# The softmax normalisation on VectorE goes between the two row maxima of a step's fourth tile, and the last small operations share one PSUM bank

## The chip, the core and the metric
The kernel runs on one core of a Trainium2 chip. The metric is the device time of one execution in microseconds. TensorE is called PE here, VectorE DVE, ScalarE ACT, GpSimd POOL; L854 is line 854 of the kernel before.

## What is computed
A transformer block without causal mask. Cross attention of 4 x 256 queries (the layer-normalised x) against 4 x 512 keys and values (the same context tensor), 16 heads of 8, then a mixture of 8 experts (top 2) and a shared expert.

```python
energy = einsum('nqhd,nkhd->nhqk', layernorm(x), ctx);  energy = where(mask == 0, -1e20, energy)
attn = softmax(energy / sqrt(8), axis=3)
x = x + einsum('nhqk,nkhd->nqhd', attn, ctx).reshape(...) @ W_out.T + b_out
t = layernorm(x);  scores = softmax(t @ gate_w.T);  top 2 of scores + gate_bias choose the experts
x = x + sum_e combine[:, e] * mlp(t, w1[e], w2[e], w3[e]) + mlp(t, sw1, sw2, sw3)   # mlp: (silu(t w1) * (t w3)) w2
```

## The kernel before, in words
The attention runs in 16 steps n (4 batches b of 4 head groups g, n = 4b + g), each in 4 passes u over 128 keys. A first sweep gives the row maxima of the scores, which the second sweep folds into the exponent. The first sweep runs LOOK = 7 tiles ahead of the second. A tile is 128 queries of two head pairs and is done in two halves ("units", c = 0 and 1). For each, PE writes 128x512 scores into a PSUM bank (max_scores, L1154), and DVE adds the mask and takes the row maximum in one instruction (row_max, L854), followed by a read of its accumulator into rmax (also L854), which raises max_taken.

In pass u of step n, PE issues in this order: at u = 3 the transpose of the last step's result (transpose_out, L1233); the two max units of tile 4n + u + 7, each followed by half of the pass's scores (L1195); the mask products (L1209); small operations of place "a"; at u = 0 and 1 the product of exponentials and values of the step before (values, L1224); small operations of place "b". ACT takes the exponential of each pass (L523). DVE issues the two row maxima of the pass, at u = 3 then normalize(n - 1) (L858: a reciprocal into rsum, L863, and a product into o_nat, L867), then what small operations need of it.

The small operations ("misc") are turn (transposes of the queries, L1098, at u = 3), shift (transposes of the row maxima's parts, L1106, at u = 1), oT (L1110, u = 0), wout (L1116, u = 1), xT (L1120, u = 0), gate (L1126, u = 3) and cwT (L1130). The PSUM banks of the max units and the small operations are settled ahead of time: in PE's order, places are numbered and take banks 7, 4, 5 in turn (RING, L198; MISC is 7, MAXB is 4). home[op] is an operation's bank and earlier[op] its previous user there. PE waits for the reader of earlier[op] before it writes (taken, L1076; L1085 and L1149). At step 15 every operation has MISC.

PE also waits for on_ok, which normalize raises, ahead of the values product of u = 0 (L1221) and of oT (L1108). GpSimd splits the maxima of step n + 1 into three bf16 parts (shift_parts, L678) once the row max of u = 0 has been read. At the start of step 15, PE waits for the readers of the last users of banks 4 and 5 (L1294, L1295) and issues h1(0), the first product of the experts, into these banks (through L1239).

Of the kernel before, what the change touches and what calls it, by code (L numbers as in the profile page):

```python
# [34 lines left out]
STEPS = B * GROUPS  # L35
KT = SK // P
# [20 lines left out]
CG = 2  # L57
# [17 lines left out]
LOOK = 7  # L75
TILES = KT * STEPS
# [34 lines left out]
def build(nc, x, ctxT, ctx, mask, maskT, wo, bo, gateT, gbias, ffn, cst, idb, outT, comb):  # L111
    with ExitStack() as st:
# [81 lines left out]
        MAXB, PVB, MISC = 4, 6, 7  # L194
# [2 lines left out]

        RING = [MISC, MAXB, MAXB + 1]  # L198

        def sooner(n, u):  # L200

            return False

        def units(n, u):

            first = CG * (KT * n + u + LOOK)
            mine = range(first + sooner(n, u - 1), first + CG + sooner(n, u))
            return [[r for r in mine if r < CG * TILES and (r < first + CG) == now] for now in (True, False)]

        def max_bank(n, w, c):  # L210

            tile = KT * n + w
            if tile < LOOK:
                return (2 if tile % 2 else MAXB) + c
            return home["max", CG * tile + c]
# [58 lines left out]
        def misc_ops(n, u, place):  # L274
            b, g = divmod(n, GROUPS)
            at = (g, u, place)
            ops = []
            if (u, place) == (1 if n else 2, "b") and n + 1 < STEPS:
                ops.append(("shift", n + 1))
            if b + 1 < B:  # L280
                ops += {(1, 3, "b"): [("turn", 2 * b + 2)], (3, 3, "a"): [("turn", 2 * b + 3)]}.get(at, [])
            if b:
                ops += {(1, 0, "a"): [("oT", b - 1)], (1, 1, "a"): [("wout", b - 1)], (2, 0, "b"): [("xT", b - 1)],
                        (2, 3, "a"): [("gate", b - 1)]}.get(at, [])
            if (n, u, place) == CWT0:
                ops.append(("cwT", 0))
            return ops
# [7 lines left out]
        TURN_AT = 3  # L295
# [14 lines left out]
        def settle(op, bank):  # L310
            home[op], earlier[op], holder[bank] = bank, holder[bank], op
# [3 lines left out]
        places = 0  # L315
        for n in range(STEPS):
            for u in range(KT):
                own, ahead = units(n, u)
                ahead = [("max", r) for r in ahead]
                for op in [("max", r) for r in own] + misc_ops(n, u, "a") + ahead + misc_ops(n, u, "b"):  # L320
                    settle(op, RING[places % len(RING)] if n < STEPS - 1 else MISC)
                    places += 1
        for op in misc_all[-5:]:
            settle(op, MISC)
# [473 lines left out]
        def _(dve):  # L798
# [33 lines left out]
            def masks_turned(b):  # L832
                dve.wait_ge(mt_in, 16 * (b + 1))
                if b >= 2:
                    dve.wait_ge(scored, KT * GROUPS * (b - 1))
                    dve.wait_ge(ms_in, 32 * (b - 1))
                V.tensor_scalar(mask_t[b % 2][:], mask_ti[:], 0.0, MASKED, ALU.is_equal, ALU.mult).then_inc(mt_ok, 1)

            def row_max(n, w, groups=range(CG)):
                b = n // GROUPS  # L840
                i, t = divmod(w, QT)
                tile = KT * n + w
                if n >= 2 and w == 0 and groups[0] == 0:
                    dve.wait_ge(sp_ok, n - 1)
                if w == 0 and n % GROUPS == 0 and b and groups[0] == 0:
                    dve.wait_ge(mask_ok, b)
                if n == 0 and groups[0] == 0:
                    dve.wait_ge(mask0_ok, t + 1)
                for c in groups:
                    dve.wait_ge(max_scored, CG * (GH * n + w) + c + 1)  # L850
                    if 0 < tile <= LOOK:
                        dve.wait_ge(max_taken, CG * (GH * n + w - 1) + c + 1)
                    col = GH * t + CG * i + c
                    V.tensor_tensor_reduce(out=junk[:, (CG * tile + c) % 3, :], in0=ps[:, max_bank(n, w, c), :], in1=mask_b[:, QT * b + t, :],  # L854
                                           scale=1.0, scalar=LOWEST, op0=ALU.add, op1=ALU.max,
                                           accum_out=rmax[:, n % 2, col:col + 1]).then_inc(max_taken, 1)

            def normalize(n):  # L858

                b, g = divmod(n, GROUPS)  # L860
                dve.wait_ge(pvt_ok, n + 1)
                o = ps[:, PVB, SQ:2 * SQ].rearrange("p (t j d) -> p t j d", t=QT, j=GH)
                V.reciprocal(rsum[:], o[:, :, :, SUM_ROW]).then_inc(rsum_ok, 1)  # L863
                dve.wait_ge(rsum_ok, n + 1)
                if g == 0 and b:
                    dve.wait_ge(misc_written, misc_at["oT", b - 1] + 1)
                V.tensor_tensor(o_nat[:, :, GH * g:GH * (g + 1), :], o[:, :, :, 0:DH],  # L867
                                rsum[:].unsqueeze(3).broadcast_to([P, QT, GH, DH]), ALU.mult).then_inc(on_ok, 1)
# [12 lines left out]
            def misc_use(what, i):  # L881
                if what == "wout":
                    residual(i)
                    stats(1, i)
                if what == "gate":
                    gate_copy(i)
# [89 lines left out]
            for n in range(STEPS):  # L976
                b, g = divmod(n, GROUPS)
                for u in range(KT):
                    if KT * n + u + LOOK < TILES:
                        row_max(*divmod(KT * n + u + LOOK, KT))  # L980
                    if u == TURN_AT and n:
                        normalize(n - 1)
                    for op in misc_ops(n, u, "a"):
                        misc_use(*op)
                    for op in misc_ops(n, u, "b"):
                        misc_use(*op)
                    if (n, u) in TURNED_AT:
                        masks_turned(TURNED_AT.index((n, u)) + 1)
                    if (n, u) in MASKS_AT:
                        masks(MASKS_AT.index((n, u)) + 1)  # L990
                    if (g, u) == (0, 0) and b + 1 < B:
                        stats(0, b + 1)
                    if (n, u) == ROUTE0:
                        route_scores(0)
                    if (n, u) == RANKS0[0]:
                        route_bias(0)
                    if (n, u) == RANKS0[1]:
                        route_ranks(0)
                    if (n, u) == RANKS0[2]:
                        route_weights(0)  # L1000
# [25 lines left out]
            c = slice(SQ * (B - 1), SQ * B)  # L1026
# [42 lines left out]
        def _(pe):  # L1069
# [6 lines left out]
            def taken(op):  # L1076

                if op:
                    what, i = op
                    pe.wait_ge(READ[what], i + 1)  # L1080
                    if op == ("xT", B - 1):
                        pe.wait_ge(xl_ok, B)
# [76 lines left out]
            def max_unit(r):  # L1159
                tile, c = divmod(r, CG)  # L1160
                max_scores(*divmod(tile, KT), [c])
# [129 lines left out]
            for n in range(STEPS):  # L1291
                for u in range(KT):
                    if (n, u) == (STEPS - 1, 0):
                        taken(holder[MAXB])  # L1294
                        taken(holder[MAXB + 1])  # L1295
                        h1(0)
                    if u == TURN_AT and n:
                        transpose_out(n - 1)
                    scores_free(n, u)
                    if (n, u) == (0, 0):  # L1300
                        for c in range(CG):
                            scores(n, u, c)
                        masked(n, u)
                    if n == 0 and u < TURN_AT:
                        fill(3)
                    own, ahead = units(n, u)
                    for c in range(CG):
                        if c < len(own):
                            max_unit(own[c])
                        if (n, u) != (0, 0):  # L1310
                            scores(n, u, 1 - c)
                    if (n, u) != (0, 0):
                        masked(n, u)
                    if (n, u) == (0, TURN_AT):
                        fill(3)
                    for op in misc_ops(n, u, "a"):
                        misc_op(*op)
                    for r in ahead:
                        max_unit(r)
                    if u in VALUES_AT and n:  # L1320
                        values(n - 1, VALUES_AT[u])
                    for op in misc_ops(n, u, "b"):
                        misc_op(*op)
# [102 lines left out]
```

## Time and profile before

| | us |
|---|---|
| runs of the kernel before (3) | 216.06, 216.21, 216.73; median 216.21 |
| profiled execution | 216.2 |
| its span, first to last instruction | 214.4 |
| granted clock of PE, mean over the span | 0.998 of full speed |
| attention, steady part (32.8 to 122.7) | 89.9, PE busy 86.5, DVE 78.7, ACT 75.2, POOL 64.3 |

The profile is of one execution. PE rows are matmuls, PEld rows their weight loads, which run beside them. A wait in brackets is idle time of that engine ahead of the instruction, with the engine whose result ended it; "issue" is idle time for which the trace shows no release. The end of a matmul is modelled, so for PE the start of the weight load behind a wait is the sharpest mark.

### The profile page before, as it was taken

Reading aid. Unit: us, or ns where it says so; the run is one execution under the profiler, and the core shown is the slowest. Engines: PE = TensorE matmul, PEld = TensorE weight load, DVE = VectorE, ACT = ScalarE, POOL = GpSimd, SP = SyncE. Lnnn points to the kernel's source line nnn. Section 1 sums busy time; section 2 is a strip of 40 time slices with the busy share of each in tenths; the row PEclk is TensorE's granted clock in tenths of the full one; section 3 lists DMA queues with packets and bytes.
Section 4 is the critical chain, followed back from the end, with each engine's and each line's share of the span. In section 5 each row is a group of like instructions: output and inputs, shape, how many; then the busy total and the mean of one; then the engine's idle time right before and its main releaser. Section 6 shows DMA issues by size and latency. Waiting matters only on the chain.

```text
span 214.4 us, 5607 instructions
## 1 busy us (share of the span) xinstructions
PE 198.8 (93%) x2166; PEld 126.7 (59%) x2166; DVE 163.9 (76%) x420; ACT 145.4 (68%) x181; POOL 130.5 (61%) x219
## 2 busy tenths in 40 slices
PE   1899899999999999999999999999989999999992
PEld 0564445454545555555444545787768888888871
DVE  4999988988798888987889701589976648667673
ACT  4773778888688887887887758568545454655541
POOL 6067897888798877927317600685804756577640
PEclk9999999999999999999999999999999999999999
DMA  6845994534018520040000004211005411322003
GB/s 166 255 98 100 295 333 141 174 80 171 3 42 224 100 83 3 3 122 6 3 0 3 0 6 137 84 66 35 2 6 148 170 50 42 139 78 62 0 0 98
DMA packets 14858, 18.91 MB, mean 88 GB/s; under 512 B 1456, under 2 KB 9456, under 8 KB 14832
## 3 DMA queue, kind: packets, MB, share of 16 engines
q1 hardware_dynamic: 14224, 18.17, 29.3%
q10 hardware_dynamic: 608, 0.39, 0.7%
q8 instruction: 17, 0.28, 0.5%
q14 instruction: 9, 0.07, 0.1%
HBM read 14.59 MB, written 0.56 MB: 71 GB/s over the span
## 4 chain that ended last, share of the span: by engine, by line
PE 62%; DVE 22%; issue 5%; ACT 4%; POOL 4%; DMA 2%; POOLq 0%; DVEq 0%; ACTq 0%
PE ps L1239 28%; DVE junk L854 14%; PE ps L1224 14%; PE ps L1154 6%; PE ps L1195 3%; PE ps L1209 3%; PE ps L1106 2%; DMA vN<-in_ctx 2%; DVE g_p L1018 1%; PE ps L1116 1%; DVE prob L1013 1%; DVE k_st L1018 1%; POOL xhat L621 1%; PE ps L1110 1%; POOL v_st L707 1%
## 5 line engine op out<-in xcount | busy, mean ns | idle before, releaser
L854 DVE CUSTOM_DVE_ANT_0 junk<-ps,mask_b 128x512 bf16<-128x512 f32 x128 | 81.6, 686 | 11.3 <-PE ps L1154 11.2
L523 ACT ACTIVATE prob<-ps 128x1024 f32<-128x1024 f32 x64 | 65.5, 1026 | 18.6 <-PE ps L1209 17.0
L786 POOL TENSOR_TENSOR prob<-prob 128x512 f32<-128x512 f32 x32 | 43.5, 1380 | 39.8 <-ACT prob L541 30.1
L1154 PE MATMUL ps<-k_st,q_st 51*64 51x512 bf16 x256 | 41.5, 391 | 2.6 <-DVE rmax L854 0.8
L1239 PE MATMUL ps<-xn_p,w_p 128*128 128x512 f32 x168 | 42.8, 398 | 0.3 <-issue 0.3
L1195 PE MATMUL ps<-q_st,k_st 51*64 51x256 bf16 x512 | 40.9, 277 | 0.0
L1239 PEld LDWEIGHTS ps<-xn_p,w_p 128*128 128x128 f32 x168 | 30.8, 188 | 7.3 <-issue 0.8
L1224 PE MATMUL ps<-prob,v_st 128*32 128x256 f32 x512 | 34.1, 385 | 1.1 <-DVE o_nat L867 0.9
L541 ACT ACTIVATE prob<-ps 128x1024 f32<-128x1024 f32 x17 | 17.5, 1029 | 16.6 <-PE ps L1239 14.7
L1154 PEld LDWEIGHTS ps<-k_st,q_st 51*64 51x64 bf16 x256 | 13.6, 104 | 20.0 <-issue 9.8
L1209 PE MATMUL ps<-mask_t,identb 64*64 64x512 bf16 x128 | 24.8, 378 | 0.0
L1209 PE MATMUL ps<-mask_s,identb 64*64 64x512 bf16 x128 | 24.6, 377 | 0.0
L1224 PEld LDWEIGHTS ps<-prob,v_st 128*32 128x32 f32 x512 | 13.6, 109 | 15.4 <-issue 7.0
L690 POOL CAST q_wide<-rmax 128x8 bf16<-128x8 f32 x16 | 5.6, 351 | 19.1 <-DVE rmax L854 19.1
L1195 PEld LDWEIGHTS ps<-q_st,k_st 51*64 51x64 bf16 x512 | 15.9, 105 | 1.7 <-issue 1.5
L1013 DVE TENSOR_TENSOR ps<-prob,ps 128x1024 f32<-128x1024 f32 x11 | 13.5, 1227 | 3.1 <-POOL prob L786 2.7
L1264 PE MATMUL ps<-identb 128*128 128x256 bf16 x48 | 8.8, 323 | 4.7 <-DMA identb<-in_idb 4.7
L1209 PEld LDWEIGHTS ps<-mask_s,identb 64*64 64x64 bf16 x128 | 12.5, 106 | 0.0
L1209 PEld LDWEIGHTS ps<-mask_t,identb 64*64 64x64 bf16 x128 | 12.2, 106 | 0.0
L1239 PE MATMUL ps<-xn_p,k_st 128*128 128x512 f32 x48 | 12.1, 395 | 0.0
L1239 PE MATMUL ps<-k_st,w_p 128*128 128x512 f32 x42 | 11.2, 402 | 0.8 <-DVE k_st L1018 0.8
L1018 DVE TENSOR_TENSOR k_st<-ps,k_st 128x1024 fp32r<-128x1024 f32 x5 | 6.1, 1225 | 6.9 <-ACT k_st L548 6.9
(139 smaller groups left out, 335.8 us busy)
## 6 DMA issues: line engine op xcount, KB each, us to landing
prob<-comb_dram SPq DMA_DIRECT2D x16, 256.0 KB, 3.3
w_raw<-in_ffn SPq DMA_DIRECT2D x9, 384.0 KB, 4.1
k_st<-k_part SPq DMA_DIRECT2D x36, 64.0 KB
mask_i<-in_mask SPq DMA_DIRECT2D x4, 512.0 KB, 5.5
mask_ti<-in_maskT SPq DMA_DIRECT2D x4, 512.0 KB, 5.8
mask_s<-mask_t SPq DMA_DIRECT2D x8, 128.0 KB, 3.0
vN<-in_ctx SPq DMA_DIRECT2D x1, 768.0 KB, 8.2
kT<-in_ctxT SPq DMA_DIRECT2D x1, 512.0 KB, 8.7
```

The source lines that it names most:

```text
L523: nc.scalar.activation(prob[n % 2][:, u].rearrange("p j q -> p (j q)"), ps[:, bank:bank + 2, :].rearrange("p a q -> p (a q)"), ACT.Exp, sc ...
L541: nc.scalar.activation(sil[v % 2], ps[:, H1(v):H1(v) + MT, :].rearrange("p m t -> p (m t)"), ACT.Silu).then_inc(sil_ok, 1)
L786: G.tensor_tensor(own, own, cb[k % 3], ALU.mult).then_inc(scaled_ok, 1)
L854: V.tensor_tensor_reduce(out=junk[:, (CG * tile + c) % 3, :], in0=ps[:, max_bank(n, w, c), :], in1=mask_b[:, QT * b + t, :], scale=1.0, sc ...
L1013: V.tensor_tensor(product(v), sil[v % 2], ps[:, bank:bank + MT, :].rearrange("p m t -> p (m t)"), ALU.mult).then_inc(gat_ok, 1)
L1018: V.tensor_tensor(g_p[v % 2][1].rearrange("p m t -> p (m t)"), product(v), g_p[v % 2][0].bitcast(F32).rearrange("p m t -> p (m t)"), ALU.s ...
L1154: ins = T.matmul(ps[half:half + RG, max_bank(n, w, c), :], rows(q_st, b, c)[:, 2 * g + i, P * t + half:P * t + half + RG], rows(k_st, b, c ...
L1195: T.matmul(ps[half:half + RG, 2 * (u % 2) + c, SQ * i:SQ * (i + 1)], rows(k_st, b, c)[:, 2 * g + i, P * u + half:P * u + half + RG], rows( ...
L1209: ins = T.matmul(ps[half:half + RG, 2 * (u % 2) + c, :].rearrange("p (i q) -> p i q", i=2), identb[RG * c:RG * (c + 1), 0, RG * c:RG * (c ...
L1224: ins = T.matmul(ps[32 * j:32 * j + 32, PVB, 0:SQ], v_st[:, n % GROUPS, u, j, :], prob[n % 2][:, u, j, :], start=(u == 0), stop=(u == KT - 1),
L1239: ins = T.matmul(ps[:, bank, :], lhs[a], rhs[b], start=start and k == 0, stop=stop and k == 2, skip_group_check=True)
L1264: T.matmul(ps[:, PVB, 0:2 * P], identb[:, 0, :], identb[:].rearrange("p a b -> p (a b)"), start=True, stop=True)
```

## The change
Three edits. On DVE, the two row maxima of a pass are issued as two calls, and at u = 3 normalize(n - 1) is issued between them. In the plan of banks, an operation takes a ring bank wherever its pass still has max units, and MISC where it has none. Passes without max units begin at (n, u) = (14, 1), so shift 15 and gate 2 of step 14 get bank 7 instead of 4 and 5, and cwT 0 comes behind gate 2. The helper sooner, which always returned False, goes, and with it the list of units issued "ahead", which was always empty; PE's order of instructions stays.

```diff
-        def sooner(n, u):
-
-            return False
-
         def units(n, u):
 
             first = CG * (KT * n + u + LOOK)
-            mine = range(first + sooner(n, u - 1), first + CG + sooner(n, u))
-            return [[r for r in mine if r < CG * TILES and (r < first + CG) == now] for now in (True, False)]
+            return range(min(first, CG * TILES), min(first + CG, CG * TILES))
...
-                own, ahead = units(n, u)
-                ahead = [("max", r) for r in ahead]
-                for op in [("max", r) for r in own] + misc_ops(n, u, "a") + ahead + misc_ops(n, u, "b"):
-                    settle(op, RING[places % len(RING)] if n < STEPS - 1 else MISC)
+                own = [("max", r) for r in units(n, u)]
+                for op in own + misc_ops(n, u, "a") + misc_ops(n, u, "b"):
+                    settle(op, RING[places % len(RING)] if own else MISC)
...
-                    if KT * n + u + LOOK < TILES:
-                        row_max(*divmod(KT * n + u + LOOK, KT))
-                    if u == TURN_AT and n:
-                        normalize(n - 1)
+                    for c in range(CG):
+                        if KT * n + u + LOOK < TILES:
+                            row_max(*divmod(KT * n + u + LOOK, KT), [c])
+                        if (u, c) == (TURN_AT, 0) and n:
+                            normalize(n - 1)
...
-                    own, ahead = units(n, u)
+                    own = units(n, u)
                     for c in range(CG):
-                        if c < len(own):
+                        if own:
                             max_unit(own[c])
...
-                    for r in ahead:
-                        max_unit(r)
```

## Rows read from the trace of the kernel before

**Rows 1.** The page, part 1: busy us, share of the span, instructions.
```profile
PE 198.8 (93%) x2166; PEld 126.7 (59%) x2166; DVE 163.9 (76%) x420; ACT 145.4 (68%) x181; POOL 130.5 (61%) x219
```
**Rows 2.** Waits: who waited for whom, us in total, times, longest.
```profile
PEld ps L1154 <- DVE rmax L854: 6.2, 19, 0.7
...
PE ps L1110 <- DVE o_nat L867: 1.4, 3, 0.5
...
PE ps L1224 <- DVE o_nat L867: 0.9, 2, 0.5
```
**Rows 3.** Chain that ended last, step 3: start us, us, what.
```profile
43.57 0.69 DVE junk L854
...
46.16 0.30 PE ps L1154
...
50.27 0.69 DVE junk L854
```
**Rows 4.** Timeline, step 3 (turn): start, us, instruction, idle before and releaser.
```profile
45.41 0.69 DVE L854 CUSTOM_DVE_ANT_0 junk<-ps,mask_b 128x512 bf16<-128x512 f32 x1
...
46.02 0.08 DVE L854 DVE_READ_ACCUMULATOR2_ANT rmax<- 128x1 f32 x1
46.02 0.20 DVE L863 RECIPROCAL rsum<-ps 128x8 f32<-128x8 f32 x1
...
46.15 0.11 PEld L1154 LDWEIGHTS ps<-k_st,q_st 51*64 51x64 bf16 x2 [0.38 <-DVE rmax L854]
...
46.40 0.68 DVE L854 CUSTOM_DVE_ANT_0 junk<-ps,mask_b 128x512 bf16<-128x512 f32 x1
...
46.71 0.59 PEld L1224 LDWEIGHTS ps<-prob,v_st 128*32 128x32 f32 x16 [0.31 <-issue]
...
47.00 0.69 DVE L854 CUSTOM_DVE_ANT_0 junk<-ps,mask_b 128x512 bf16<-128x512 f32 x1
...
49.82 0.40 PE L1154 MATMUL ps<-k_st,q_st 51*64 51x512 bf16 x2
```
**Rows 5.** Timeline, VectorE behind the normalisation in step 6 (gate).
```profile
67.76 0.17 DVE L878 COPY lg<-ps 128x16 f32<-128x16 f32 x1
67.84 0.68 DVE L854 CUSTOM_DVE_ANT_0 junk<-ps,mask_b 128x512 bf16<-128x512 f32 x1
```
**Rows 6.** Timeline, step 8 and the oT behind it.
```profile
79.56 0.69 DVE L854 CUSTOM_DVE_ANT_0 junk<-ps,mask_b 128x512 bf16<-128x512 f32 x1
...
81.02 0.23 DVE L867 TENSOR_TENSOR o_nat<-ps,rsum 128x64 f32<-128x64 f32 x1
...
81.36 0.20 PEld L1110 LDWEIGHTS ps<-cs,o_nat 128*128 128x128 f32 x2 [0.80 <-DVE rmax L854]
```
**Rows 7.** Timeline, behind step 2: values and the next shift.
```profile
40.01 1.07 PE L1224 MATMUL ps<-prob,v_st 128*32 128x256 f32 x16 [0.45 <-DVE o_nat L867]
...
42.41 0.24 POOL L696 TENSOR_TENSOR q_wide<-s_rest,q_wide 128x8 bf16<-128x8 f32 x1
...
42.79 0.23 PEld L1106 LDWEIGHTS ps<-identb,q_wide 128*128 128x128 bf16 x4 [0.41 <-issue]
```
**Rows 8.** Timeline, values at the start of step 14.
```profile
117.05 1.07 PE L1224 MATMUL ps<-prob,v_st 128*32 128x256 f32 x16 [0.45 <-DVE o_nat L867]
```
**Rows 9.** Timeline, step 14 up to the first expert product.
```profile
118.52 0.37 ACT L486 COPY xn<-ps 128x256 f32<-128x256 f32 x1 [0.84 <-PE ps L1120]
...
119.22 0.25 POOL L696 TENSOR_TENSOR q_wide<-s_rest,q_wide 128x8 bf16<-128x8 f32 x1
...
119.98 0.23 PEld L1106 LDWEIGHTS ps<-identb,q_wide 128*128 128x128 bf16 x4 [0.41 <-issue]
...
121.82 0.61 PE L1126 MATMUL ps<-gate_sb,xn 128*128 128x8 f32 x4
...
122.47 0.17 DVE L878 COPY lg<-ps 128x16 f32<-128x16 f32 x1 [0.28 <-PE ps L1126]
122.71 1.23 PEld L1239 LDWEIGHTS ps<-xn_p,w_p 128*128 128x128 f32 x6 [0.38 <-issue]
```

## The prediction

> **What bounds the kernel now.** I read the busy shares first. PE stands at 93%, but PE is pipelined here and waits inside that figure, so the share only says where to look [rows 1]. The list of waits says which waits of PE the change can touch. It aims at the waits for o_nat, the output of the normalisation: three at L1110 and two at L1224, together 2.3 us. Beside them stands the other thing PE waits for from VectorE, the row maxima: 19 weight loads at L1154, 6.2 us [rows 2]. The chain of work that ended last then shows what one step of the attention loop costs. In step 3 it runs from the first row max of its pass u = 2 (43.57) through four row maxima on VectorE to PE's L1154 at 46.16, and from there on PE alone until the next step's row max at 50.27: 6.70 us, of which some 2.6 us belong to VectorE and 4.1 us to PE, in series [rows 3]. So neither engine has slack in this loop. VectorE hands over to PE once a step, at one point, and whatever moves that point moves the whole step. The question is which instruction is at that point in which step.
>
> **The hand-over.** It is set by the bank ring. L198 and L321 give banks 7, 4, 5 in turn to every row-max unit and small operation, so each unit waits for the reader of the one three places back (L321 with L1149). I call the four row maxima of u = 2 and 3 a, b, c, d, and those of the next step's u = 0 e, f. Walking the ring through the 13 steps whose normalisation is moved (n = 1 to 13; in 14 and 15 no row maxima are left at u = 3) gives three kinds:
> - A "turn" or "gate" stands at u = 3 (n = 1, 3, 5, 6, 7, 9, 10, 11: eight steps). The ring then runs b, c, d, turn, e, f, and f waits for d.
> - n = 4, 8, 12: nothing at u = 3, then e, f, oT. The oT transpose waits for d by its bank, and for o_nat by its data.
> - n = 2 and 13: nothing at u = 3 and no oT. Only the values product waits, for o_nat.
>
> The trace bears out the first kind: in step 3 the accumulator read of d ends at 46.02 + 0.08 = 46.10 and the load of f starts at 46.15 [rows 4].
>
> **Part 1, the normalisation between c and d.** Nothing is added or removed on VectorE. Two instructions swap places with one row max. The pair costs 0.38 us of its queue: the reciprocal starts at 46.02, the next row max at 46.40 [rows 4]. One row max costs 0.61 (45.41 to 46.02) [rows 4]. So d ends 0.38 later and o_nat 0.61 earlier. The transpose that feeds the normalisation has long been issued: PE queues it ahead of c and d. e starts at the same time as before. No DMA is issued by either instruction, and the GpSimd casts that read the maxima wait for f, not for d.
>
> *Eight turn/gate steps.* f on PE starts at 46.15 + 0.38 = 46.53. Queued behind f on PE are half of the scores, the masks, values, u = 1, the shift and the next a, all in the series part of the loop. VectorE's own f is not later: it starts now at 47.00, and with PE's matmul at 46.54 plus the 0.45 from a unit's first matmul to its row max (49.82 to 50.27) it could start at 46.99 [rows 3, 4]. On the other side nothing is won, since values starts 0.56 behind f's load (46.15 to 46.71) with only the usual issue gap ahead of it, so it doesn't wait for o_nat here [rows 4]. Cost 8 x 0.38 = **+3.04**. In gate steps a copy of 0.17 stands behind the pair (67.76) and the next row max starts at 67.84 instead of 67.76 [rows 5]. The copy stays behind d, so 0.38 holds there too. The bound above is 0.46 (0.38 and those 0.08) if it does not; the bound below is 0, if some slack in PE's part swallows it. I take 0.38, as PE waits for none of its other inputs between f and a.
>
> *Three oT steps.* o_nat ends at 81.25 and the oT load starts at 81.36 [rows 6]. After the change o_nat is there 0.61 earlier, but the bank is free only when d has been read: c starts at 79.56, so d at 79.56 + 0.61 + 0.38 = 80.55, read at 81.16 + 0.08 = 81.24. With the 0.05 from the read to the load (as 46.10 to 46.15) the load starts at 81.29 [rows 4, 6]. The old wait for data becomes a wait for the bank. Gain 3 x 0.07 = **-0.21**, between 0 and that.
>
> *Two free steps.* In step 2 the values product waits 0.45 for o_nat, until 40.01 [rows 7]. With o_nat 0.61 earlier the whole wait goes. What is late next is the shift of that pass: its GpSimd parts are ready at 42.41 + 0.24 = 42.65 and hang on f's row max, which doesn't move. PE loads it at 42.79 now and would reach it at 42.34, so with the 0.05 of a hand-over it starts at 42.70, and 0.09 of the 0.45 is left [rows 4, 7]. At n = 13 the same wait of 0.45 goes [rows 8]. There the parts are ready at 119.22 + 0.25 = 119.47 and PE would reach the shift at 119.98 - 0.45 = 119.53, so all of it passes [rows 9]. Gain 0.09 + 0.45 = **-0.54**, at least 0 and at most 0.90.
>
> **Part 2, the banks.** The ring walk changes for three operations only. Before, shift 15 sat in bank 4 and gate 2 in bank 5, the two that the first expert product h1(0) overwrites, so L1294 and L1295 made PE wait for the gate's copy by VectorE. The gate matmuls end at 121.82 + 0.61 = 122.43, the copy runs 122.47 to 122.64, h1(0) loads at 122.71 [rows 9]. After it, h1(0) waits only for row maxima read 4 us earlier, and VectorE's copy is off PE's path. its load could start at 122.43: **-0.28**, at least 0.07 (load idle 0.38 against the 0.31 that PE shows as issue ahead of such a load) [rows 4, 9]. The new waits are covered: shift 15 waits for the xT copy, done at 118.52 + 0.37 = 118.89, a microsecond before its load at 119.98; gate 2 waits for the shift's copy and cwT for the gate's copy, each over half a step ahead [rows 9]. If that cover were gone, it would cost one such copy, 0.37.
> The Trainium skill (Perfetto Trace Analysis, Optimizing Tensor Performance, Matmuls) says that independent matmul groups should rotate through different banks, so that the copy-out of one runs beside the next. It speaks against one bank for these three. By it the sum would be about 0.37 higher; the copies' times above say that nothing is near enough to wait.
>
> **Sum.** +3.04 - 0.21 - 0.54 - 0.28 = +2.01 us. The profiled execution took 216.2 us with a span of 214.4, and the median of the runs is 216.21, so no correction: 216.2 + 2.0 = **218.2 us**. All terms are on the chain until h1(0). What follows hangs on PE and its own products, so it moves as a block.
>
> **Rivals.**
> - *The old waits go and none replaces them.* Three and two waits of 0.45 us and the 0.28 of h1(0): 216.2 - 2.53 = 213.7. For it: the five waits are the only ones named o_nat [rows 2]. Against: the ring puts d in front of f. It needs d's lateness to be free. Chance 0.04. The Trainium skill (Perfetto Trace Analysis, Optimization Strategy) advises just this step, to find an engine's gaps and make the dependency that ends them start sooner; by it the time would be near this one.
> - *PE's part has slack.* The eight delays are swallowed between f and the next a, by a wait that now hides behind "issue". Only the gains stay: 216.2 - 1.03 = 215.2, faster. It decides from 0.38 us of slack in that part. Against: the same gaps of 0.31 and 0.41 stand behind each product in every step. Chance 0.08.
> - *Half is swallowed*, 0.19 a step: 216.2 + 1.52 - 1.03 = 216.7. Chance 0.08.
> - *The delays come in full and the gains don't*, since what PE wins after n = 2 and 13 and ahead of h1(0) is caught by the next wait (exponentials, shift, VectorE's routing): 216.2 + 3.0 = 219.2. Chance 0.12.
> - *Forecast*, 218.2, with its own range 217.6 to 218.9: down by the larger gain of the free steps (0.36) and a delay swallowed once or so, up by missing gains of the oT steps, h1(0) and n = 13. Chance 0.68.
>
> **Numbers.** A measurement here can tell about 0.3% (0.65 us) from no change. Faster by more than that: the first two, 0.12. Within: 0.09. Slower: 0.79. The range holds the forecast and the case without gains, and reaches down to a third of the delays swallowed: 217.0 to 219.3.
>
> **What would show it.** In the changed profile: the wait of L1154's loads for row maxima grows by about 3 us; the 6.70 us from a to a in step 3 becomes 7.08; the pass from a in step 2 to a in step 3 gets shorter by some 0.1; oT's loads wait for the row max and no longer for o_nat; nothing waits for o_nat; h1(0) follows the gate matmuls without a gap. The prediction is wrong if the step with a turn stays at 6.70 although f is late, or if f is not late.

## The result and the profile after

| | before | changed |
|---|---|---|
| median of 4 runs each | 216.15 us | 218.48 us (218.38 to 219.03) |
| ratio, 95% interval | | 1.0104 (1.0087 to 1.012) |
| profiled execution, span | 216.2, 214.4 | 218.48, 216.7 |

The change made the kernel 1.0% slower. The forecast was 218.2 us with a range of 217.0 to 219.3. Lines of the changed kernel are 5 to 7 lower: L848 is the row max, L857 and L861 the normalisation, L1093 turn, L1101 shift, L1105 oT, L1121 gate, L1149 the max units, L1219 values, L1228 the transpose ahead of the normalisation, L1234 the expert products.

The page, part 1, has the same instructions and nearly the same work; it answers to [rows 1]:
```profile
PE 199.2 (92%) x2166; PEld 126.9 (59%) x2166; DVE 163.7 (76%) x420; ACT 146.2 (67%) x181; POOL 132.0 (61%) x219
```
The waits of the changed kernel (us in total, times, longest), beside [rows 2]:
```profile
PEld ps L1149 <- DVE rmax L848: 9.1, 19, 0.8
...
PE ps L1149 <- DVE rmax L848: 4.5, 10, 0.5
PE ps L1105 <- DVE rmax L848: 1.1, 3, 0.4
PE ps L1101 <- POOL q_wide L690: 1.1, 3, 0.5
...
PE ps L1219 <- ACT prob L517: 0.2, 1, 0.2
```
Every wait for o_nat is gone, which was 2.3 us. The loads of the max units wait 2.9 us more for the row maxima (6.2 to 9.1), the three oT have changed from o_nat to the row max, and the shift waits for GpSimd's parts, three times.

The timeline of step 3 in the changed kernel, beside [rows 4]:
```profile
45.63 0.69 DVE L848 CUSTOM_DVE_ANT_0 junk<-ps,mask_b 128x512 bf16<-128x512 f32 x1
...
46.24 0.08 DVE L848 DVE_READ_ACCUMULATOR2_ANT rmax<- 128x1 f32 x1
46.24 0.20 DVE L857 RECIPROCAL rsum<-ps 128x8 f32<-128x8 f32 x1
...
46.48 0.23 DVE L861 TENSOR_TENSOR o_nat<-ps,rsum 128x64 f32<-128x64 f32 x1
46.62 0.68 DVE L848 CUSTOM_DVE_ANT_0 junk<-ps,mask_b 128x512 bf16<-128x512 f32 x1
...
47.23 0.08 DVE L848 DVE_READ_ACCUMULATOR2_ANT rmax<- 128x1 f32 x1
...
47.36 0.10 PEld L1149 LDWEIGHTS ps<-k_st,q_st 51*64 51x64 bf16 x2 [0.75 <-DVE rmax L848]
```
c starts at 45.63, the pair at 46.24, d at 46.62. d is read at 47.23 + 0.08 = 47.31, and f loads 0.05 later. The idle ahead of that load is 0.75 where it was 0.38. The chain of the changed kernel shows what that does to the step, beside [rows 3]:
```profile
44.41 0.69 DVE junk L848
...
46.33 0.13 DVE rsum L857
...
46.48 0.23 DVE o_nat L861
46.71 0.60 DVE junk L848
...
47.37 0.30 PE ps L1149
...
51.48 0.69 DVE junk L848
```
From a to a it is 51.48 - 44.41 = 7.07 us, against 6.70. The normalisation now stands in the chain, between two row maxima.

The starts of the transposes at u = 3 (L1233 before, L1228 after) cut both timelines into steps. Those that begin steps 3 and 4, before and after:
```profile
43.90 0.44 PE L1233 MATMUL ps<-cs,pv_sb 128*128 128x128 f32 x2
...
50.60 0.44 PE L1233 MATMUL ps<-cs,pv_sb 128*128 128x128 f32 x2
```
```profile
44.74 0.44 PE L1228 MATMUL ps<-cs,pv_sb 128*128 128x128 f32 x2
...
51.81 0.44 PE L1228 MATMUL ps<-cs,pv_sb 128*128 128x128 f32 x2
```
Each number below is the distance to the next one, before and after:

| step | before | after | difference |
|---|---|---|---|
| 1 / 3 / 6 / 7 / 10 / 11 (turn or gate) | 6.70 | 7.07 | +0.37 each |
| 5 / 9 | 7.07 | 7.44 / 7.45 | +0.37 / +0.38 |
| 4 / 8 / 12 (oT) | 7.59 / 7.60 / 7.59 | 7.53 | -0.06 / -0.07 / -0.06 |
| 2 (free) | 6.61 | 6.62 | +0.01 |
| 13 (free) | 6.56 | 6.21 | -0.35 |
| 14 (h1(0)) | 7.33 | 6.88 | -0.45 |

These sum to +2.97 - 0.19 - 0.34 - 0.45 = +1.99 us. Two parts lie outside. The first transpose stands at 31.05 where it was at 30.59, +0.46, ahead of anything that the change touches. What follows the last transpose takes 82.12 us (134.58 to 216.7) where it took 82.27, -0.15. Together: +2.30, the difference of the spans.

The two places where a gain was smaller than the old wait, and the one where it was larger, in the timeline of the changed kernel (step 3's shift, step 14's shift, the gate and h1(0)):
```profile
43.27 0.23 POOL L690 TENSOR_TENSOR q_wide<-s_rest,q_wide 128x8 bf16<-128x8 f32 x1
...
43.62 0.24 PEld L1101 LDWEIGHTS ps<-identb,q_wide 128*128 128x128 bf16 x4 [0.92 <-DVE rmax L848]
43.65 0.38 PE L1101 MATMUL ps<-identb,q_wide 128*128 128x128 bf16 x4 [0.47 <-POOL q_wide L690]
...
122.49 0.26 POOL L690 TENSOR_TENSOR q_wide<-s_rest,q_wide 128x8 bf16<-128x8 f32 x1
...
122.86 0.24 PEld L1101 LDWEIGHTS ps<-identb,q_wide 128*128 128x128 bf16 x4 [0.56 <-issue]
...
124.71 0.61 PE L1121 MATMUL ps<-gate_sb,xn 128*128 128x8 f32 x4
125.15 1.00 PEld L1234 LDWEIGHTS ps<-xn_p,w_p 128*128 128x128 f32 x5
...
125.38 0.17 DVE L872 COPY lg<-ps 128x16 f32<-128x16 f32 x1
```
Both shifts now start 0.11 to 0.12 us behind the end of GpSimd's last part (43.50 to 43.62, 122.75 to 122.86), so GpSimd bounds them. The load at 43.62 has the row maximum as its releaser, but the matmul behind it names GpSimd's q_wide. And h1(0) loads 0.44 us behind the gate's first matmul, ahead of VectorE's copy, where it was 0.89 us, behind the copy [rows 9].

### The profile page after: what moved, and what is told of

It reads as the page before. It is cut to its first block, busy times and chain, and to the rows that moved or that the text cites. A ratio compares the mean times of both kernels' runs of the same rounds, so it can differ in the third digit from the quotient of the medians.

```text
span 216.7 us, 5607 instructions
## 1 busy us (share of the span) xinstructions
PE 199.2 (92%) x2166; PEld 126.9 (59%) x2166; DVE 163.7 (76%) x420; ACT 146.2 (67%) x181; POOL 132.0 (61%) x219
## 4 chain that ended last, share of the span: by engine, by line
PE 60%; DVE 24%; issue 4%; POOL 4%; ACT 4%; DMA 2%; POOLq 0%; DVEq 0%; ACTq 0%
PE ps L1234 28%; DVE junk L848 15%; PE ps L1219 13%; PE ps L1149 6%; PE ps L1204 3%; PE ps L1190 3%; PE ps L1101 2%; DMA vN<-in_ctx 2%; DVE g_p L1013 1%; DVE o_nat L861 1%; PE ps L1111 1%; DVE prob L1008 1%; DVE k_st L1013 1%; POOL xhat L615 1%; PE ps L1105 1%
## 5 line engine op out<-in xcount | busy, mean ns | idle before, releaser
L848 DVE CUSTOM_DVE_ANT_0 junk<-ps,mask_b 128x512 bf16<-128x512 f32 x128 | 81.8, 686 | 13.8 <-PE ps L1149 13.7
L780 POOL TENSOR_TENSOR prob<-prob 128x512 f32<-128x512 f32 x32 | 44.6, 1414 | 37.7 <-ACT prob L535 27.4
L1149 PE MATMUL ps<-k_st,q_st 51*64 51x512 bf16 x256 | 41.6, 391 | 5.5 <-DVE rmax L848 4.5
L1234 PE MATMUL ps<-xn_p,w_p 128*128 128x512 f32 x168 | 42.8, 398 | 0.0
L1234 PEld LDWEIGHTS ps<-xn_p,w_p 128*128 128x128 f32 x168 | 30.8, 188 | 6.9 <-issue 0.4
L1219 PE MATMUL ps<-prob,v_st 128*32 128x256 f32 x512 | 34.1, 385 | 0.2 <-ACT prob L517 0.2
L1149 PEld LDWEIGHTS ps<-k_st,q_st 51*64 51x64 bf16 x256 | 13.6, 104 | 23.1 <-issue 9.9
L1219 PEld LDWEIGHTS ps<-prob,v_st 128*32 128x32 f32 x512 | 13.4, 109 | 14.5 <-issue 7.3
L1234 PE MATMUL ps<-xn_p,k_st 128*128 128x512 f32 x48 | 12.1, 395 | 0.0
L1234 PE MATMUL ps<-k_st,w_p 128*128 128x512 f32 x42 | 11.1, 400 | 0.8 <-DVE k_st L1013 0.8
L454 ACT COPY q_st<-ps 128x512 bf16<-128x512 bf16 x16 | 9.4, 586 | 2.9 <-PE ps L1101 2.8
```

The source lines that it names most:

```text
L454: nc.scalar.copy(q_st[b][:, 2 * g:2 * g + 2, :].rearrange("p r q -> p (r q)"), ps[:, home["shift", n], 0:SQ].bitcast(BF16)).then_inc(shift ...
L780: G.tensor_tensor(own, own, cb[k % 3], ALU.mult).then_inc(scaled_ok, 1)
L1149: ins = T.matmul(ps[half:half + RG, max_bank(n, w, c), :], rows(q_st, b, c)[:, 2 * g + i, P * t + half:P * t + half + RG], rows(k_st, b, c ...
L1219: ins = T.matmul(ps[32 * j:32 * j + 32, PVB, 0:SQ], v_st[:, n % GROUPS, u, j, :], prob[n % 2][:, u, j, :], start=(u == 0), stop=(u == KT - 1),
L1234: ins = T.matmul(ps[:, bank, :], lhs[a], rhs[b], start=start and k == 0, stop=stop and k == 2, skip_group_check=True)
```

## The experiments

The theory: a step is VectorE's work up to the read of one row maximum, then PE's work. In eight steps that row maximum is d, so whatever stands ahead of d costs its full time. The rivals: the loss comes with moving or splitting the normalisation as such; VectorE's load counts, not the place; PE's part has slack. In all of them, "before" is the kernel before, run on the same chip.

**Only the eight steps.**
```diff
-                    if KT * n + u + LOOK < TILES:
-                        row_max(*divmod(KT * n + u + LOOK, KT))
-                    if u == TURN_AT and n:
-                        normalize(n - 1)
+                    for c in range(CG):
+                        if KT * n + u + LOOK < TILES:
+                            row_max(*divmod(KT * n + u + LOOK, KT), [c])
+                        if u == TURN_AT and n and c == (0 if n in (1, 3, 5, 6, 7, 9, 10, 11) else 1):
+                            normalize(n - 1)
```


> The swap is made only in the eight steps with a turn or gate at u = 3 (n = 1, 3, 5, 6, 7, 9, 10, 11), banks as before. Theory (the ring puts d in front of f): each of the eight steps is 0.38 us longer, 216.15 + 3.0 = 219.2, and nothing is won. Rival (the loss comes with splitting or moving the normalisation as such, in every step alike): 8/13 of the loss of the whole change, 217.6 to 217.9. Rival (the 0.46 us that the changed kernel's profile shows ahead of step 1 belong to the change): 219.6, and the first turn's transposes take 1.0 us instead of 0.6 here too.

219.23 us against 216.12, ratio 1.0133 (1.0105 to 1.0161). In its profile the eight steps take 7.07 to 7.08 and 7.45, all others what they take before (6.61, 7.59 three times, 6.57, 7.33). The loss sits in these eight steps alone, and it is the whole of 3.0 us. (The profiled execution took 220.03 us, since its part ahead of the first transpose was 1.0 us longer as well; more on that below.) The rival of a loss in every step falls, and so does slack in PE's part.

**Only the banks.**
```diff
-                    settle(op, RING[places % len(RING)] if n < STEPS - 1 else MISC)
+                    settle(op, RING[places % len(RING)] if own else MISC)
```


> Only the bank plan is changed, the normalisation stays behind both row maxima. Theory: from the gate's first matmul to h1(0)'s falls from 0.92 us to 0.47, nothing else moves: 215.7. By the prediction's own 0.28: 215.9. Rival (it depends on PE having come earlier through the swap): 216.15, unchanged. Rival (one bank makes shift 15, gate 2 or cwT wait for the copy ahead of it): 216.2 or more.

215.64 us against 216.12, ratio 0.9977 (0.9961 to 0.9992). This part is a gain by itself and doesn't hang on the swap. Step 14 takes 6.89 instead of 7.33, all other steps are as before within 0.01. Its timeline:
```profile
121.86 0.61 PE L1126 MATMUL ps<-gate_sb,xn 128*128 128x8 f32 x4
122.30 0.77 PEld L1239 LDWEIGHTS ps<-xn_p,w_p 128*128 128x128 f32 x4
...
122.51 0.17 DVE L878 COPY lg<-ps 128x16 f32<-128x16 f32 x1 [0.27 <-PE ps L1126]
```

**Only the swap**, in all 13 steps, with the banks as before.
```diff
+                    for c in range(CG):
+                        if KT * n + u + LOOK < TILES:
+                            row_max(*divmod(KT * n + u + LOOK, KT), [c])
+                        if u == TURN_AT and n and c == (0 if True else 1):
+                            normalize(n - 1)
```


> The swap in all 13 steps, banks as before. Theory: eight times 0.38, less 0.2 for the oT steps and 0.35 behind step 13, and h1(0) now waits for a gate copy that VectorE reaches late, behind its routing: 0.45 to 0.6 more than the whole change, 218.9 to 219.1. If the bank plan is worth nothing by itself: 218.5 as the whole change.

218.53 us against 216.12, ratio 1.01 (1.0077 to 1.0123). That is 0.4 us under what was expected, and as fast as the whole change. The medians don't show the 0.45 of the banks; its profile does, and has an offset beside it: step 14 does take 7.34 against 6.88, but the first transpose stands at 30.44 and not 31.05. The steps between differ by 0.42 (103.95 against 103.53 from the first to the last transpose), the starts by 0.61 the other way. The worry about VectorE's routing was over-sized: h1(0) loads 0.91 behind the gate's first matmul, against 0.89 before.

**Only the five steps in which f doesn't wait for d, with the banks.**
```diff
...
+                        if u == TURN_AT and n and c == (0 if n in (2, 4, 8, 12, 13) else 1):
+                            normalize(n - 1)
...
+                    settle(op, RING[places % len(RING)] if own else MISC)
```


> The swap only where f does not wait for d (n = 2, 4, 8, 12, 13), with the bank plan. Theory: 216.15 - 0.2 (three oT steps) - 0.35 (step 13) - 0.45 (h1(0)) = 215.15, faster than both kernels. Rival (splitting costs in every step): above 216. Rival (0.46 us ahead of step 1 belong to the changed code): 215.6.

215.27 us against 216.12, ratio 0.9952 (0.9933 to 0.9971). This version beats both kernels: it keeps the gains (oT steps 7.52 to 7.53, step 13 6.19, step 14 6.89) and leaves the eight steps at 6.70 and some 7.1. Steps 5 and 9 take 7.12 and 7.10 against 7.07. Over the banks alone (215.64 us) the intervals of the ratios overlap, so the medians don't tell the two apart. The profiles do: from the first to the last transpose it takes 100.60 us, and 101.09 with the banks alone.

**The changed kernel once more.** No edit.

> The changed kernel once more, to settle the 0.46 us that its profile showed ahead of step 1 (the first turn's transposes took 1.01 us, not 0.61). If the start varies from execution to execution and is no part of the change: the median falls towards 216.1 + 2.0 = 218.1, with profiles of either kind, and the first transpose behind step 0 stands at 30.4 to 31.1 as in the other kernels. If it belongs to the changed code: 218.5 again and 31.05 again.

218.62 us against 216.17, ratio 1.0107 (1.0084 to 1.0131); its runs reach from 217.96 to 219.2. From the first to the last transpose its profile has the same 103.53 us as the first one. The start is 30.88, with 1.01 us again for the first turn. Neither expectation is met cleanly: the median didn't fall, and the start isn't 31.05 either. The kernels that have the same instructions up to there are compared further below.

**The normalisation ahead of c.**
```diff
-                    if KT * n + u + LOOK < TILES:
-                        row_max(*divmod(KT * n + u + LOOK, KT))
                     if u == TURN_AT and n:
                         normalize(n - 1)
+                    if KT * n + u + LOOK < TILES:
+                        row_max(*divmod(KT * n + u + LOOK, KT))
```
The banks are as in the changed kernel.

> The normalisation stands ahead of both row maxima of the fourth tile, with the bank plan. o_nat is ready 0.6 us earlier than in the changed kernel, d ends at the same time as there. Theory (only d's end counts): a step with a turn or gate takes 7.07 us as in the changed kernel, an oT step 7.53, the total is within 0.3 us of the changed kernel's. Rival (what counts is how early o_nat is ready): 0.3 us or more faster. Rival (c, now late too, holds up e): each of the eight steps 0.1 to 0.3 longer, 219.5 to 221.

218.50 us against 216.17, ratio 1.0107 (1.0083 to 1.0131), the changed kernel's time. The eight steps take 7.07 to 7.08 and 7.44 to 7.45, the oT steps 7.52 to 7.53. Its timeline in step 3:
```profile
45.12 0.20 DVE L863 RECIPROCAL rsum<-ps 128x8 f32<-128x8 f32 x1
...
46.71 0.08 DVE L854 DVE_READ_ACCUMULATOR2_ANT rmax<- 128x1 f32 x1
...
46.85 0.11 PEld L1154 LDWEIGHTS ps<-k_st,q_st 51*64 51x64 bf16 x2 [0.37 <-DVE rmax L854]
```
The normalisation starts a row max earlier (45.12, with a at 43.89), d is read at 46.79 and f loads 0.06 later. In these steps, whether it stands ahead of c or between c and d makes no difference. c is late too, and e follows it in the ring, but that does not lengthen the steps. Step 13 takes 6.41 us, against 6.21 in the changed kernel; the cause of that is open.

**More VectorE work between c and d.** The normalisation stays behind both row maxima, the banks are as before. In the eight steps, two more small instructions come between c and d.
```diff
+            def pad():
+                ...
+                V.tensor_copy(idle_out[:, 0:k], cs[:, 0:k]).then_inc(idle_ok, 1)
+                dve.wait_ge(idle_ok, pads[0])
+                V.tensor_tensor(idle_out[:, k:], cs[:, 0:k * DH], cs[:, 0:k * DH], ALU.mult).then_inc(idle_ok, 1)
...
+                        if u == TURN_AT and c == 1 and n:
+                            normalize(n - 1)
+                        if u == TURN_AT and c == 0 and n in (1, 3, 5, 6, 7, 9, 10, 11):
+                            pad()
```


> The normalisation stays behind both row maxima and the banks are as before. In the eight steps with a turn or gate, VectorE gets two more small instructions of the normalisation's size (a copy of 8 elements and a product of 64 from constants, results unused) between c and d. Theory: d is late by their time, some 0.3 to 0.4 us, and each of the eight steps is longer by all of it: 218.5 to 219.5, although the normalisation itself hasn't moved ahead of anything. Rival (the loss comes from where the normalisation is read): under 216.7.

225.27 us against 216.17, ratio 1.0419 (1.0396 to 1.0442): much more than expected. The eight steps take 7.04 to 10.26 us.

**The same work behind d.** As above with `c == 1` for pad().

> The same two instructions in the same eight steps, but behind d and the normalisation. VectorE has exactly the work of the kernel with them between c and d. Theory (VectorE's load doesn't count, only what stands ahead of d): within 0.3 us of before, 216.1 to 216.4. Rival (VectorE's throughput in the step counts): 218.5 to 219.5 like the other.

221.27 us against 216.17, ratio 1.0228 (1.0205 to 1.0251). The place is worth 4 us of the 9.1, but this one isn't free either, so as a test of place alone it isn't clean. The copy does not cost what it was meant to. The rows of the two instructions in the kernel with them between, grouped by line (durations are minimum, median, maximum in ns):
```profile
L879 DVE COPY idle_out<-cs x8: 167/636/1808, 32.3 to 110.2; 128x8 f32<-128x8 f32 x8
L882 DVE TENSOR_TENSOR idle_out<-cs x8: 224/226/255, 33.8 to 111.1; 128x64 f32<-128x64 f32 x8
```
A copy of 8 elements per partition took from 0.17 to 1.81 us. So the test was made again with two other instructions:

**Two small reductions in place of the copy and the product, between c and d, and behind d.**
```diff
-                V.tensor_copy(idle_out[:, 0:k], cs[:, 0:k]).then_inc(idle_ok, 1)
+                V.tensor_reduce(idle_out[:, 0:k], cs[:, 0:2 * k].rearrange("p (a b) -> p a b", b=2), AX.X, ALU.max).then_inc(idle_ok, 1)
...
-                V.tensor_tensor(idle_out[:, k:], cs[:, 0:k * DH], cs[:, 0:k * DH], ALU.mult).then_inc(idle_ok, 1)
+                V.tensor_reduce(idle_out[:, k:2 * k], cs[:, 0:k * DH].rearrange("p (a b) -> p a b", b=DH), AX.X, ALU.max).then_inc(idle_ok, 1)
```


> As the run with two more instructions between c and d in the eight steps, but with two small reductions (8 results from 16 and from 64 elements of a constant) in place of the copy and the product, since the copy took up to 1.85 us beside GpSimd's work. Theory: their pair costs VectorE's queue 0.38 to 0.5 us, each of the eight steps is longer by the same, 219.2 to 220.2. Rival (VectorE's added work as such, or its place doesn't matter): the same time as the kernel with them behind d.

> The same two reductions behind d and the normalisation. Theory: the load of f follows the read of d 0.05 us later as before and the steps stay at 6.70; what is late now is e, f and the next step's two, each by 0.4 us and with about that much to spare: 216.1 to 217.0. Rival: 219.2 to 220.2 like the kernel with them between.

Between: 218.38 us against 216.41, ratio 1.0094 (1.0077 to 1.011). Behind: 216.42 against 216.41, ratio 1.0009 (0.9998 to 1.002). The timeline of step 3, first with the pair between:
```profile
45.79 0.17 DVE L879 TENSOR_REDUCE idle_out<-cs 128x8 f32<-128x16 f32 x1
...
45.99 0.22 DVE L882 TENSOR_REDUCE idle_out<-cs 128x8 f32<-128x64 f32 x1
46.12 0.68 DVE L856 CUSTOM_DVE_ANT_0 junk<-ps,mask_b 128x512 bf16<-128x512 f32 x1
46.73 0.08 DVE L856 DVE_READ_ACCUMULATOR2_ANT rmax<- 128x1 f32 x1
...
46.87 0.11 PEld L1172 LDWEIGHTS ps<-k_st,q_st 51*64 51x64 bf16 x2 [0.71 <-DVE rmax L856]
```
and with the pair behind:
```profile
46.33 0.08 DVE L856 DVE_READ_ACCUMULATOR2_ANT rmax<- 128x1 f32 x1
...
46.46 0.11 PEld L1172 LDWEIGHTS ps<-k_st,q_st 51*64 51x64 bf16 x2 [0.38 <-DVE rmax L856]
...
46.70 0.16 DVE L879 TENSOR_REDUCE idle_out<-cs 128x8 f32<-128x16 f32 x1
```
The pair costs VectorE's queue 0.33 us (45.79 to 46.12), and each of the eight steps with it between takes 7.03 or 7.40, 0.33 more. The same instructions behind d leave f where it was: six of the eight steps stay at 6.70 and 7.07. The other two (6.94 in step 1, 7.03 in step 6, against 6.70) show that the place behind d isn't without a limit. In step 1 the next shift is late:
```profile
36.12 0.23 POOL L698 TENSOR_TENSOR q_wide<-s_rest,q_wide 128x8 bf16<-128x8 f32 x1
...
36.47 0.24 PEld L1124 LDWEIGHTS ps<-identb,q_wide 128*128 128x128 bf16 x4 [0.64 <-DVE rmax L856]
```
It starts 0.12 us behind the end of GpSimd's last part (36.35), and these parts are made from the row maximum of f, which the pair delays.

The two kernels have the same instructions and differ in their place alone. From the first to the last transpose they take 104.20 and 102.13 us, 2.07 apart, and their medians are 1.96 apart. This settles the theory for the turn and gate steps: same engine, same work, same steps, and the place decides whether the pair costs 0.33 us or, in six of eight, nothing.

Their distances to the kernel before need more care. What follows the last transpose took 81.7 us in all four kernels with added instructions, and 82.0 to 82.3 in the eight others. So it is a coincidence that the kernel with the pair behind d takes the time of before: it loses 0.6 us in steps 1 and 6 and wins 0.6 in the expert part. In the same way the one with the pair between loses 8 x 0.33 = 2.6 in its steps, wins 0.6, and shows 2.0, under the expected 219.2 to 220.2; the pair was also cheaper than the 0.38 to 0.5 allowed for. Why the expert part is shorter in these four is open.

## Why the prediction was right, and where it was off

The time, 218.48 against 218.2, is inside the range, and the sign and the mechanism of the large term are as forecast. That the sum fits so closely is luck in part: two terms were mis-sized, by 0.20 and 0.17 us, in opposite directions. Step by step:

- *Eight turn or gate steps, +3.04.* Right in place, mechanism and size: +2.97 measured, 0.37 to 0.38 in each. Shown by the kernel with these eight alone, by the one with the normalisation ahead of c, and by the reductions in the two places.
- *The "slack" and "half" rivals.* Both fall: with the eight alone, the whole 3.0 us arrives.
- *Three oT steps, -0.21.* Right: -0.19. PE's wait for o_nat has become one for d, which the waits name.
- *Two free steps, -0.54.* Mis-sized, -0.34 measured. The term took 0.05 us from the end of GpSimd's last part to the shift's load, which is what it takes from VectorE's accumulator read to a load. From GpSimd it takes 0.11 to 0.12 here. So step 2 had almost nothing left to win (+0.01 for -0.09), and step 13 gave 0.35 for 0.45: there the prediction had the parts ready 0.06 ahead of PE and saw no limit; a hand-over of 0.11 explains half of the missing 0.10, and the rest is open. That the shift is what is late next was right.
- *The banks, -0.28.* Mis-sized: -0.45. The term let h1(0) start at the end of the gate's matmuls as the trace prints it (121.82 + 0.61). These ends are modelled; with nothing to wait for, the next load starts 0.44 us behind the first of them. The start of an earlier row of the same kind would have been the sharper mark. The Trainium skill (Perfetto Trace Analysis, Optimizing Tensor Performance, Matmuls) has groups rotate through banks. The measurement went the other way here: the banks-only kernel moves two more operations (shift 15 and gate 2) into the bank of their neighbours and is faster, 0.9977. Where each copy is done long before the next group, rotation has nothing to hide, and here it put a late copy in front of h1(0).
- *The rival "the old waits go and none replaces them"*, 213.7. The old waits did go. What replaced them was the wait for d.
- *All terms lie before h1(0), what follows moves as a block.* Nearly: -0.15 us behind it. One instruction of VectorE in the expert part, the same in both chains, was shorter; before and after:
```profile
154.14 2.12 DVE k_st L1018
```
```profile
156.60 1.97 DVE k_st L1013
```
That fits the 0.15; why it was shorter is open.

- *Not in the prediction: the start.* The profile of the changed kernel has 0.46 us more ahead of the first transpose, so the two sums, 2.01 forecast and 1.99 measured in the steps, agree better than the totals (218.2 and 218.48).

**What stays open.** Whether that 0.46 belongs to the changed kernel. Here are the first turn's transposes in it and in the kernel with only the swap, whose instructions and waits are the same up to step 14:
```profile
9.42 1.01 PE L1093 MATMUL ps<-identb,q_wide 128*128 128x128 bf16 x8 [0.18 <-DVE q_wide L958]
```
```profile
9.26 0.61 PE L1099 MATMUL ps<-identb,q_wide 128*128 128x128 bf16 x8 [0.59 <-DVE q_wide L964]
```
The granted clock of this stretch is 1.00 in both, so it is not the granted clock. The profiles show 0.61 us for these eight in seven kernels, 0.73, 0.88 and 0.93 in one each, and 1.01 in both profiles of the changed kernel. The first transpose of step 1 stands between 30.44 and 30.65 in six of the seven, and at 31.62 in the kernel with the eight steps alone; there the granted clock was 0.93 of full speed from 5 to 30 us. With 0.88 it stands at 30.82, in the two profiles of the changed kernel at 30.88 and 31.05. So the start is not the same in executions whose instructions up to there are the same, and the fastest run of the changed kernel, 217.96, lies 2.1 us above the fastest of before, 215.85, close to the 2.0 of the steps. But 1.01 in two profiles of two leaves room for a cause in the code, and no run separates the two.

## What to carry to other kernels

In a loop in which two engines hand over to each other once a pass, find the one instruction at the hand-over and count what stands ahead of it in its queue. Here an instruction pair moved in front of it cost its whole time in each of those passes, although VectorE was busy for only 76% of the span, and the wait that the move was to remove was replaced by the one it made. With a rotating set of buffers, walk the rotation for each pass, since small operations shift it: here the same move costs 0.37 us in eight steps, wins 0.06 in three and 0.35 in one, and changes nothing in one. Made only in those last five, together with the new bank plan, it gives 215.27 us, faster than either kernel.

## What the runs showed of the hardware

A copy of 128x8 floats on VectorE took as long as the GpSimd instruction that ran beside it. Between c and d in step 3, in the kernel with the copy there:
```profile
47.23 1.80 POOL L723 TENSOR_TENSOR w_p<-w_raw,w_p 128x768 fp32r<-128x768 f32 x1
...
47.25 1.81 DVE L879 COPY idle_out<-cs 128x8 f32<-128x8 f32 x1
```
Started 0.02 us behind a product of GpSimd, the copy ended 0.03 us behind it (49.03 and 49.06). The two kernels with this copy have sixteen of them. In fourteen a GpSimd instruction was running, and the copy ended 0.02 to 0.04 us behind the end of one; the two with none beside them took 0.16 and 0.17 us. Small reductions at the same place took 0.164 to 0.166 us in all eight, whatever GpSimd did. The Trainium skill (SBUF — State Buffer, SBUF: two separate sides) says that VectorE and GpSimd share one pair of ports as an exclusive lock, for which VectorE's two-port modes compete, and its instructions with two SBUF inputs where GpSimd's instruction reads SBUF. The trace agrees for the copy, which ends with GpSimd's instruction; in which mode the copy ran no row shows. The normalisation's product reads PSUM and did not stretch (0.224 to 0.225 us in all sixteen, before and after). With a copy such as this one in its place the change would have cost more than 0.37 us a step: with copy and product between c and d the eight steps took 9.5 us more in all, 1.2 each on average.
